# Two context attentions of a four-layer block: from groups of four batches to a staggered pipeline of single batches

## What was changed

One batch at a time, and the scores built twice.

Both attentions become one straight list of steps for each engine, sorted so that the steps of batch b lie 4.2 units behind those of batch b-1; the lists interleave up to four batches. Within a batch:

- the keys are four masked copies (`keys4`), each with one head out of each strip of 32 rows; products contract over 32 rows of a strip, with two strips to a half
- the scores are built with queries on the partitions (`s1`), only for the maximum; then again with the 77 keys on the partitions (`s2`), into which a product of a selecting tile with the transposed negative maxima subtracts the maximum; exp reads these from PSUM and no probability is transposed
- the sums of the probabilities are products with `head_rows`, the values are a diagonal tile `vals4`, both written on column strips of 32
- the output projection is one product with the weights themselves
- z is computed on GpSimd, and the statistics for the next layer norm are taken per batch in the list of VectorE.

The bodies of the functions taken out are those of the listing above; below, they and the rest of the removed lines are left out, except for the tiles.

```diff
+def staggered(stages, step):
+    return [(name, b) for _, b, name in sorted((when + step * b, b, name) for name, when in stages for b in range(B))]
...
-        keys_bd = sb("keys_bd", [P, B, HA, TC])
+        arena = sb("arena", [P, 9 * B * P])
...
+        pick4 = sb("pick4", [P, 4])
+        keys4 = sb("keys4", [P, B, 4, TC])
...
+        vals4 = bd_flat[0:TC, 0:4096].rearrange("p (b i n) -> p b i n", b=B, i=4)
...
+        pick = v[:, 2, :].rearrange("p (i t) -> p i t", i=4)
+        head_rows = v[0:TC, 3, 0:P].rearrange("p (i m) -> p i m", i=4)
+        neg, negT, sumsT, oT = yT, tmp, base, mid
+        def probs16(b):
+            return probs[0:TC, 2 * (b % 2):2 * (b % 2) + 2, :].rearrange("p a n -> p (a n)")\
+                .rearrange("p (g n) -> p g n", g=4)
...
+        XA_STEP = 4.2
+        XA_POOL = staggered((("rstd", -1.5), ("norm", 0.0)), XA_STEP)
+        XA_PE = staggered((("zT", 0.8), ("q", 1.5), ("s1 0", 2.3), ("s1 1", 3.7), ("negT", 5.0), ("s2 0", 5.7),
+                           ("s2 1", 6.8), ("sums", 9.4), ("mix", 11.2), ("proj", 12.2)), XA_STEP)
+        XA_ACT = staggered((("zT", 1.0), ("q", 1.8), ("negT", 5.2), ("exp 0", 6.8), ("exp 1", 8.0)), XA_STEP)
+        XA_DVE = staggered((("max 0", 2.8), ("max 1", 4.1), ("recip", 9.9), ("scale", 11.7), ("x", 12.6),
+                            ("stats", 13.1), ("moments", 13.5)), XA_STEP)
+        XA_SMALL = ps[:, 6, 0:P]
...
+        def pool_batch_rstd(pool, name, first=0, last=B):
+            base_count, some = PER_BATCH[name], slice(first, last)
+            pool.wait_ge(S["ln_moments"], base_count + last)
+            pool.tensor_scalar(guarded8[:, some], moments8[:, some, 1], LN_EPS, None, ALU.add)\
+                .then_inc(S["ln_guarded"], last - first)
+            pool.wait_ge(S["ln_guarded"], base_count + last)
+            pool.tensor_tensor(rstd8[:, some], guarded8[:, some], minus_half[:, some], ALU.pow)\
+                .then_inc(S["ln_rstd"], last - first)
+        def pool_norm(pool, n, b):
+            n0 = B * n
+            pool.wait_ge(S["ln_rstd"], PER_BATCH[n] + b + 1)
+            if b >= 4:
+                pool.wait_ge(S["xa_zT_psum"], n0 + b - 3)
+            pool.tensor_scalar(z[:, b % 4, :], x[:, b, :], moments8[:, b, 0:1], rstd8[:, b:b + 1], ALU.subtract,
+                               ALU.mult).then_inc(S["xa_normed"], 1)
...
+            pool.memset(vals4, 0.0).then_inc(S["vals4_clear"], 1)
+            pool_batch_rstd(pool, 0)
+            for b in range(B):
+                pool_norm(pool, 0, b)
...
+            pool.wait_ge(S["eh_psum"], EX0)
+            pool.memset(vals4, 0.0).then_inc(S["vals4_clear"], 1)
+            pool.wait_ge(S["vals4_clear"], 2)
+            pool.wait_ge(S["vals_ready"], 1)
+            for i in range(4):
+                pool.tensor_copy(diagonal(vals4, i), same_heads(vals[0:TC, :, :], i)).then_inc(S["vals4_ready"], 1)
+            for stage, b in XA_POOL:
+                if stage == "rstd":
+                    pool_batch_rstd(pool, 1, b, b + 1)
+                else:
+                    pool_norm(pool, 1, b)
+            for b in range(B):
+                pool_batch_rstd(pool, "moe1", b, b + 1)
...
         def act_context_attention(act, n):
...
+            n0 = B * n
+            for stage, b in XA_ACT:
+                if stage == "zT":
+                    act.wait_ge(S["xa_zT_psum"], n0 + b + 1)
+                    if b >= 4:
+                        act.wait_ge(S["xa_q_psum"], n0 + b - 3)
+                    act.activation(zT[:, b % 4, :], XA_SMALL, ACT.Copy).then_inc(S["xa_zT"], 1)
+                elif stage == "q":
+                    act.wait_ge(S["xa_q_psum"], n0 + b + 1)
+                    if b >= 4:
+                        act.wait_ge(S["xa_s2"], 2 * (n0 + b - 3))
+                    act.activation(q[:, b % 4, :], XA_SMALL, ACT.Identity,
+                                   bias=col("L1_xattn_bq") if n else bq0[:, 0:1]).then_inc(S["xa_q"], 1)
+                elif stage == "negT":
+                    act.wait_ge(S["xa_negT_psum"], n0 + b + 1)
+                    if b >= 2:
+                        act.wait_ge(S["xa_s2"], 2 * (n0 + b - 1))
+                    act.activation(negT[:, b % 2, :], XA_SMALL, ACT.Copy).then_inc(S["xa_negT"], 1)
+                else:
+                    hf = int(stage[-1])
+                    act.wait_ge(S["xa_s2"], 2 * (n0 + b) + hf + 1)
+                    if b >= 2:
+                        act.wait_ge(S["xa_mixed"], n0 + b - 1)
+                    act.activation(probs16(b)[:, 2 * hf:2 * hf + 2, :], ps[0:TC, 2 + 2 * hf:4 + 2 * hf, :], ACT.Exp,
+                                   scale=SC16).then_inc(S["xa_probs"], 1)
         def act_keys(act, n):
+            act.wait_ge(S["family_ready"], 1)
             act.wait_ge(S["keys_psum"], n + 1)
...
+            for i in range(4):
+                act.activation(keys4[:, NL:B, i, :], keys_psum(n)[:, 1, :].rearrange("p (b t) -> p b t", t=TC), ACT.Copy,
+                               scale=family[:, i:i + 1]).then_inc(S["keys_hi"], 1)
             act.wait_ge(S["vals_psum"], n + 1)
...
+            if n == 0:
+                act.wait_ge(S["vals4_clear"], 1)
+                for i in range(4):
+                    act.activation(diagonal(vals4, i), same_heads(vals_psum(n), i), ACT.Copy)\
+                        .then_inc(S["vals4_ready"], 1)
+            else:
+                act.activation(vals[0:TC, :, :], vals_psum(n), ACT.Copy).then_inc(S["vals_ready"], 1)
...
+        def dve_batch_stats(dve, name, b, at_step):
+            if at_step == "stats":
+                dve.bn_stats(stats8[:, b, :], x[:, b, :]).then_inc(S["ln_stats"], 1)
+            else:
+                dve.wait_ge(S["ln_stats"], PER_BATCH[name] + b + 1)
+                dve.bn_aggr(moments8[:, b, :], stats8[:, b, :]).then_inc(S["ln_moments"], 1)
+        def dve_context_attention(dve, n, turn, next_norm):
+            n0 = B * n
+            for stage, b in XA_DVE:
+                if stage[:3] == "max":
+                    hf = int(stage[-1])
+                    dve.wait_ge(S["xa_s1"], 2 * (n0 + b) + hf + 1)
+                    if b >= 2:
+                        dve.wait_ge(S["xa_negT_psum"], n0 + b - 1)
+                    dve.tensor_reduce(neg[:, b % 2, :].rearrange("p (g i) -> p g i", g=4)[:, 2 * hf:2 * hf + 2, 0:4],
+                                      ps[:, 0:2, 0:4 * TC].rearrange("p g (i t) -> p g i t", t=TC), AX.X, ALU.max,
+                                      negate=True).then_inc(S["xa_neg"], 1)
+                elif stage == "recip":
+                    dve.wait_ge(S["xa_sums"], n0 + b + 1)
+                    if b >= 2:
+                        dve.wait_ge(S["xa_o"], n0 + b - 1)
+                    dve.reciprocal(sumsT[:, b % 2, :], ps[:, 7, 0:P]).then_inc(S["xa_recip"], 1)
+                elif stage == "scale":
+                    dve.wait_ge(S["xa_mixed"], n0 + b + 1)
+                    dve.wait_ge(S["xa_recip"], n0 + b + 1)
+                    if b >= 2:
+                        dve.wait_ge(S["xa_proj"], n0 + b - 1)
+                    dve.tensor_tensor(oT[:, b % 2, :], ps[:, 7, P:2 * P], sumsT[:, b % 2, :], ALU.mult)\
+                        .then_inc(S["xa_o"], 1)
+                elif stage == "x":
+                    dve.wait_ge(S["xa_proj"], n0 + b + 1)
+                    dve.scalar_tensor_tensor(x[:, b, :], XA_SMALL, gates[:, n:n + 1], x[:, b, :], ALU.mult,
                                              ALU.add).then_inc(S["x_updated"], 1)
+                else:
+                    if stage == "stats":
+                        dve.wait_ge(S["x_updated"], turn[0] + b + 1)
+                    dve_batch_stats(dve, next_norm, b, stage)
         def dve_keys(dve, n):
...
+            dve.wait_ge(S["keys_psum"], n + 1)
+            for i in range(4):
+                dve.tensor_scalar(keys4[:, 0:NL, i, :], keys_psum(n)[:, 0, :].rearrange("p (b t) -> p b t", t=TC),
+                                  family[:, i:i + 1], None, ALU.mult).then_inc(S["keys_lo"], 1)
...
+            for b in range(B):
+                dve_batch_stats(dve, 0, b, "stats")
+            for b in range(B):
+                dve_batch_stats(dve, 0, b, "moments")
             dve.wait_ge(S["const_step"], FIRST_CONSTS)
+            dve.tensor_reduce(family[:, :], head_mask[:, :].rearrange("p (g j) -> p j g", g=4), AX.X, ALU.add)\
+                .then_inc(S["family_ready"], 1)
+            dve.tensor_reduce(pick4[:, :], ident[:, :].rearrange("p (g i) -> p i g", g=4)[:, 0:4, :], AX.X, ALU.add)\
+                .then_inc(S["pick_step"], 1)
+            dve.wait_ge(S["pick_step"], 1)
+            dve.tensor_copy(pick, pick4[:, :].unsqueeze(2).broadcast_to([P, 4, P])).then_inc(S["pick_step"], 1)
+            dve.wait_ge(S["family_ready"], 1)
             dve_keys(dve, 0)
...
             dve.wait_ge(S["gates_ready"], 1)
...
+            dve.wait_ge(S["const_step"], EARLY_CONSTS)
```

(167 more changed lines are left out.)

130 lines of the change are left out of this document (36 added, 94 removed).

## The program it belongs to

```python
def _L0_xattn_ref(q, k, v, Wq, bq, Wk, bk, Wv, bv, Wo, bo):
    HEADS, D_MODEL = 16, 128
    D_K = D_MODEL // HEADS
    ...
    qh = (q @ Wq + bq).reshape(B, LQ, HEADS, D_K).transpose(0, 2, 1, 3)
    kh = (k @ Wk + bk).reshape(B, LKV, HEADS, D_K).transpose(0, 2, 1, 3)
    vh = (v @ Wv + bv).reshape(B, LKV, HEADS, D_K).transpose(0, 2, 1, 3)
    scores = jnp.einsum('bhqd,bhkd->bhqk', qh, kh) * (1.0 / np.sqrt(D_K))
    attn = jax.nn.softmax(scores, axis=-1)
    out = jnp.einsum('bhqk,bhkd->bhqd', attn, vh)
    return out.transpose(0, 2, 1, 3).reshape(B, LQ, D_MODEL) @ Wo + bo
...
x = x + tanh(g_xattn[0]) * _L0_xattn_ref(_layernorm(x), ctx_512, ctx_512, ...)
x = x + tanh(g_ffn[0]) * _L0_ffn_ref(_layernorm(x), ...)        # soft mixture of experts
x = x + tanh(g_xattn[1]) * _L1_xattn_ref(_layernorm(x), ctx_512, ctx_512, ...)
x = x + tanh(g_ffn[1]) * _L1_ffn_ref(_layernorm(x), ...)        # routed mixture of experts
# layers 2 and 3
```

## Baseline

| | us |
|---|---|
| kernel, median of 3 runs | 811.18 (806.34 to 814.22) |
| the profiled execution, span | 808.6 |
| TensorE matmul busy | 645.0 (80%) |
| VectorE busy | 437.0 (54%) |
| ScalarE busy | 355.6 (44%) |
| GpSimd busy | 113.4 (14%) |

### One profiled run, no edit

The page is one execution under the profiler, slowest core; times in us unless marked ns, Lnnn a source line. Parts: engine busy times, 40 slices in busy tenths (PEclk is TensorE's granted clock), DMA queues, the critical chain, the costliest instruction groups (busy, mean ns, idle before and its releaser), DMA issues.

```text
span 808.6 us, 11825 instructions
## 1 busy us (share of the span) xinstructions
PE 645.0 (80%) x3681; PEld 451.4 (56%) x3681; DVE 437.0 (54%) x1216; ACT 355.6 (44%) x984; POOL 113.4 (14%) x192
## 2 busy tenths in 40 slices
PE   3888678799968887689958897998889799724956
PEld 2666446543456555458855576587557657523322
DVE  5868466400058684341285744484574448475445
ACT  2545376345415461023157852464785236323121
POOL 8705100000018000000040011001000100121000
PEclk9999898799989997599979995699999669957769
DMA  3307000012110000037100000000000000000000
GB/s 76 101 1 143 0 0 0 1 53 69 36 52 1 0 0 0 1 107 230 28 2 0 2 1 0 1 2 0 0 0 0 0 0 0 1 0 0 0 1 26
DMA packets 24387, 18.89 MB, mean 23 GB/s; under 512 B 3141, under 2 KB 20448, under 8 KB 24353
## 3 DMA queue, kind: packets, MB, share of 16 engines
q1 hardware_dynamic: 22189, 15.13, 6.3%
q0 software_dynamic: 896, 2.88, 1.8%
q10 hardware_dynamic: 1268, 0.46, 0.2%
HBM read 17.95 MB, written 0.52 MB: 23 GB/s over the span
## 4 chain that ended last, share of the span: by engine, by line
PE 58%; DVE 16%; ACT 12%; issue 7%; DVEq 3%; POOL 1%; DMA 1%; ACTq 1%; SPq 0%; POOLq 0%
PE ps L1670 4%; PE ps L1539 3%; PE ps L1787 3%; PE ps L1544 3%; PE ps L1525 3%; ACT probs L753 3%; ACT eo L753 3%; PE ps L1549 3%; PE ps L1483 3%; DVE negmax L1051 2%; PE ps L1509 2%; PE ps L1579 2%; PE ps L1516 2%; PE ps L1734 2%; PE ps L1663 2%
## 5 line engine op out<-in xcount | busy, mean ns | idle before, releaser
L510 POOL TENSOR_TENSOR guarded<-moments,eps 128x2 f32 (+1 forms) x36 | 7.4, 204 | 338.9 <-DVE moments L991 337.6
L1051 DVE TENSOR_REDUCE negmax<-ps 128x8 f32<-128x616 f32 x48 | 38.1, 794 | 21.8 <-PE ps L1516 16.8
L1483 PE MATMUL ps<-keys_bd,q 128*128 x128 | 41.1, 462 | 10.5 <-ACT probs L768 10.0
L1455 PE MATMUL ps<-ident,z 128*128 128x128 f32 x56 | 17.3, 374 | 37.0 <-DVE z L1003 18.6
L1327 DVE COPY eo<-ps 128x1024 f32 x4 | 4.9, 1224 | 71.2 <-PE ps L1675 71.2
L501 POOL TENSOR_TENSOR guarded<-moments,eps 128x2 f32<-128x2 f32 x20 | 3.9, 194 | 237.6 <-DVE moments L986 237.6
L1525 PEld LDWEIGHTS ps<-ident,eo 128*77 128x77 f32 (+1 forms) x256 | 28.7, 146 | 14.9 <-ACT eo L753 9.0
L1525 PE MATMUL ps<-ident,eo 128*77 128x128 f32 (+1 forms) x256 | 33.0, 276 | 4.8 <-ACT eo L753 4.8
L1525 PEld LDWEIGHTS ps<-ident,probs 128*77 128x77 f32 (+1 forms) x256 | 29.8, 148 | 12.0 <-ACT probs L753 6.6
L1483 PEld LDWEIGHTS ps<-keys_bd,q 128*128 128x128 f32 x128 | 24.5, 205 | 21.1 <-issue 15.4
L1525 PE MATMUL ps<-ident,probs 128*77 128x128 f32 (+1 forms) x256 | 33.7, 277 | 2.9 <-ACT probs L753 2.4
(11 more groups left out here) (361 smaller groups left out, 1628.6 us busy)
## 6 DMA issues: line engine op xcount, KB each, us to landing
probs<-in_L_ffn_W SPq DMA_DIRECT2D x16, 256.0 KB, 3.3
w1e<-in_L_ffn_w SPq DMA_DIRECT2D x8, 256.0 KB, 2.5
w2e<-in_L_ffn_w SPq DMA_DIRECT2D x8, 256.0 KB
w1e<-in_L_ffn_W SPq DMA_DIRECT2D x8, 256.0 KB, 2.9
w2e<-in_L_ffn_W SPq DMA_DIRECT2D x8, 256.0 KB
a_li<-in_L_xattn_a_li_w POOLq DMA_DIRECT2D x6, 256.0 KB, 6.6
x<-in_x SPq DMA_DIRECT2D x1, 512.0 KB, 4.6
a_wq<-in_L_xattn_a_wq POOLq DMA_DIRECT2D x2, 256.0 KB, 6.2
```

Of the source, the lines that this page charges most:

```text
L1051: dve.tensor_reduce(per_head(negmax, l, hf), scores8(l, T), AX.X, ALU.max)\
L1455: pe.transpose(dst(l), src(l), ident[:, :]).then_inc(S[done], 1)
L1483: m = pe.matmul(bank(l, g)[:, 0:4 * TC], q[:, l, :], keys_bd[:, NL * i + l, h:h + 4, :], start=True, stop=True)
```

## A guess before measuring

The prediction took TensorE to bound both context attentions. Eight batches of 8.5 us plus 7 us of fill and drain made 75 us each, 6 us more for both; with 19 us saved around them, 811 + 6 - 19 = 798 us, range 770 to 832.

## Measured

Run time went up by 14.0%.

The changed kernel takes 924.93 us (median of 4 runs, 920.49 to 926.55) against 810.86 us before: ratio 1.140, 95% interval 1.135 to 1.145. It is 114 us slower. The profiled execution has a span of 923.4 us, against 808.6 us.

What follows compares the result with a forecast made beforehand.

Steps and rivals of the forecast that it cites:

- tiles on different row strips run in pairs: Second score build: assumed that 32-row products on different row strips run in pairs, 4.3 us a batch at most.
- the strongest way to a slower kernel: Both attentions: 32-row tiles run one after another, the builds cost 5.6 us a batch more, kernel about 888 us.
- 8.5 us a batch: Both attentions: TensorE's time for one batch, taken from a range of 8.3 to 8.9 us.
- The terms of the builds: Score builds, per batch: 1.3 us for the first, 4.3 us at most (3.7 us at column-tile rate) for the second.
- the sums, the mixing, the projection and the small products: Rest of a batch on TensorE: 0.9 us each for sums and mixing, 0.7 us projection, 0.8 us small products.
- fill and drain of 7 us: Each attention: 7 us of pipeline fill and drain beside eight batches, 75 us together.
- the time around the attentions: Around both attentions: about 6 us saved before the first, 7 us before the second, 3 us behind each; 19 us.
- The 10 us ahead of the second attention: Second attention: 10 us pass between an update of x and the first transpose; about 7 us to be saved there.
- the expected gain: Whole kernel: 6 us more in the attentions, 19 us less around them, from 811 to 798 us.

Runs made afterwards that it cites:

- all 128 rows: The changed kernel with every product of the second score build contracting over all 128 rows instead of 32, computing another thing; 908.0 us, ratio to before 1.123.

## Looking back

### Why the prediction was wrong

I forecast 798 us (770 to 832); the kernel takes 924.9 us.

**The main cause: TensorE ran at 1.2 GHz through nearly all of both attentions.** The forecast took every product's time from rows at full clock, since the attentions of before ran at a granted clock of 0.95 to 1.00, and put no other clock among its rivals. That is the step that failed. In the changed kernel a batch takes 16.07 us, with the sums (sixteen 128-column products on column tiles) at 1.87 us instead of about 0.9 us. When only the rows used by each product of the second score build were doubled, from 32 to 64, with count, columns and banks unchanged and the waits in the same places, the clock came up in part of the periods; those take 10.4 us, TensorE being busy for 9.1 us instead of 14.8 us, and the kernel took 870.7 us. At 10.4 us throughout, the attentions would be 16 x (16.07 - 10.4) = 91 us shorter: an estimate for most of the 114 us. With the build of the changed kernel put on all four row strips at a time, the same products and output took 832.7 us; 58 us of that gain are an estimate for the build halved at 1.2 GHz, the other 34 us for the clock.

The second build, on two strips of 32 rows for 7.2 us of each 16 us, did not lower the clock. It was low before: in attention 1 it fell between 300 and 302 us, in the fill, with TensorE busy for half of the time, and the build's first product starts at 302.73 us. What the runs show is that with this build the clock doesn't come back, and that with more rows in use it does: in attention 0, from the same low start, it came up within the first half of the first batch's second build when the products had 64 rows, and never did with 32. Want of work isn't the reason, since TensorE is busy for 14.80 of 16.07 us here, 7.6 us of them without a wait, and was busy for 31 of 36 us before. Whether this build would hold a clock that is already up, and so whether a fill without waits would have saved it, no run shows. Nor do the runs say why rows count. The Trainium skill, in "TensorE: Matmul & The Clock Gate", Part 1, says that the clock follows how busy the engine has been. By busy time alone this trace doesn't agree: busier than before, it stayed at the lower level. By that rule the clock would have come back up and a batch would have taken some 10.4 us.

**Right: tiles on different row strips run in pairs.** The forecast assumed it and named its failure as the strongest way to a slower kernel (888 us, at full clock). With both products of a pair on one strip a step took 0.85 us instead of 0.43 us and the kernel 1033.5 us. So the kernel came out slower even than the 888 us of that case, by another mechanism than the one named.

**Mis-sized: 8.5 us a batch.** Even at full clock the period is 10.4 us, 9.1 us of it TensorE's work. The terms of the builds were about right (3.8 us for the second in pairs of 64 rows, where 4.3 us at most was taken, or 3.7 us, which is 3.6 us when worked out again; 1.3 us for the first); the sums, the mixing, the projection and the small products came out 0.1 to 0.3 us above their terms each. What was missing are the waits around the small products, 1.3 us in each batch: TensorE waits 0.46 us for the copy of q, which the next score product reads, and 0.50 us for the update of x and 0.37 us for the copy of the maxima, because the projection, the maxima and z share one PSUM bank. They are about as long at 1.2 GHz. At 10.4 us the pipeline is slower than the loop it replaces, at 9.0 us a batch.

**Mis-sized: fill and drain of 7 us.** From the first transpose of z to the first transpose of the next part, attention 0 takes 142.0 us, 13.4 us more than eight periods of 16.07 us. Part of that is the clock too; no run separates it.

**Right in kind, somewhat large: the time around the attentions.** 19 us were expected. The first attention starts 7.5 us earlier (6 us forecast) and the second 3.3 us earlier after the combining products (7 us forecast), and 3.0 us came off in what follows the router's counting. The 10 us ahead of the second attention were misread: for over half of them TensorE was still at the combining products (until 237.04 us), and it waited for z for only 3.75 us, so 7 us were not to be had there:

```profile
228.00 9.04 PE L1681 MATMUL ps<-eo,keys_bd 128*128 128x128 f32 x64 [1.43 <-DVE eo L1327]
240.79 0.33 PE L1455 MATMUL ps<-ident,z 128*128 128x128 f32 x1 [3.75 <-DVE z L1003]
```

All of this is small beside the rest, and no run took these parts alone.

**Where the expected gain went.** The transposes and the VectorE passes were taken away (VectorE is busy 3.59 us a batch), but TensorE bounds the stage, it received the 32 products a batch of the second build, and nearly all of its work ran at half the clock. By the estimate above, with the clock up 924.9 - 91 = 834 us would still have been 23 us slower than before.

### What to carry to other kernels

A product's time from a stage that runs at 2.4 GHz holds in a new stage only if that stage has the clock; here a stage with nearly half of its time in pairs of 32-row products never got it back after a fill with waits, although TensorE was 92% busy. Where small contractions can't be avoided, try the products on all four row strips side by side: here that took 92 us off with the same arithmetic. And when a pipeline lets several small products share one PSUM bank, count a wait of TensorE for the reader of that bank: here two such waits made 0.9 us of each batch (no run took them away).

### What the runs showed of the hardware that was not expected

- The clock column can be wrong at the start of a trace: it shows 1.00 through attention 0 of the changed kernel, with the durations of a full period equal to those of attention 1, where it shows 0.50. The duration of a known shape (1.87 against 1.02 us for the sums) is the safer reading.
- The clock fell and rose again inside each period of 10.12 us in the kernel with four strips (0.83 in the mean).
- The clock was not simply up or down with the number of rows: from 50 to 82 us it was 1.00 in the mean with all 128 rows, 0.82 with pairs of 64 rows, and 0.84 with four strips of 32. How many rows in use are enough stays open, and so does what pairs on two strips of 32 rows would take at full clock, since no run had the changed kernel's own build there.
